# A fused attention and expert block: Pool normalises the exponentials of six tiles, the second tokens are only centred, and three engines get a new order

### What is the reference?

```python
def layernorm(x, eps=1e-5):                     # x: 4 x 256 tokens of 512
    return (x - mean(x)) / sqrt(var(x) + eps)

# 1. attention over 64 context rows: 32 heads of 16, 8 key groups of 4 heads
q = layernorm(x) @ w_q.T
k, v = ctx @ w_k.T, ctx @ w_v.T
s = einsum('bghnd,bgsd->bghns', q, k) / 4
p = softmax(where(mask, s, finfo.min), axis=-1)
x = x + tanh(g_xattn) * (einsum('bghns,bgsd->bghnd', p, v) @ w_out.T)

# 2. 64 experts of rank 8, the best 16 of each token
u = layernorm(x)
r = (u @ Wq_w.T) @ keys.T                        # 64 logits for each token
gate = softmax of the 16 largest logits, 0 elsewhere
z = (u @ A_w.T).reshape(64, 8) * gate
x = x + tanh(g_ffn) * (z @ B_w.T) * 2
```

### What was edited?

There are four parts, and new orders of the calls on all four engines.

1. For tiles 2 to 7 Pool multiplies each bank of exponentials (128x512, SBUF) by the reciprocals before PE transposes it. The widening, the transposes of the reciprocals, their copy and DVE's product are then left to tiles 0 and 1. The high and low parts of the attention output are taken from PSUM. The reciprocals are made in two halves for each tile and in two sets of buffers.
2. The second tokens are centred on DVE and not scaled. Their inverse deviation goes into the router's exponential as a scale, and into the factor of the gates.
3. The router reads its logits in PSUM and no longer copies them, and the sum of the gates is accumulated by the instruction that makes them.
4. DVE's chains (router, gate sums, second statistics) are cut into single calls, placed apart in its list.

```diff
+            def shares(t, j):                                   # Pool
+                pool.wait_ge(rden_ready, 2 * t + j // 2 + 1)
+                bank = bank_probs(t, j).rearrange("p g (h s) -> p g h s", s=CT)
+                each = rden[:, t % 2, 2 * (j // 2):2 * (j // 2) + 2, HG * (j % 2):HG * (j % 2 + 1)]
+                signal(pool.tensor_tensor(bank, bank, each.unsqueeze(3).to_broadcast([P, 2, HG, CT]), ALU.mult),
+                       share_done, SB * (t - FIRST_SHARED) + j + 1)
...
             root2(1)                                            # Pool's list
+            shares(2, 0)
...
+            shares(3, 3)
             keys_hi(2, 0)
...
             root2(2)
+            shares(4, 0)
...
             root2(3)
+            shares(5, 0)
...
             keys_hi(3, 0)
...
             def attention_hi(t):                                # ACT
-                act.copy(flat(attn_hi[:]), attn).then_inc(attn_hi_done, 1)
+                if t < FIRST_SHARED:
+                    act.wait_ge(attn_done, t + 1)
+                    act.copy(flat(attn_hi[:]), attn).then_inc(attn_hi_done, 1)
+                else:
+                    act.wait_ge(pv_ready, t + 1)
+                    act.copy(flat(attn_hi[:]), ps_m[0][:]).then_inc(attn_hi_done, 1)
...
-                act.activation(e_exp[:], logits[:], ACT.Exp, bias=neg_top[:]).then_inc(e_exp_done, 1)
+                act.activation(e_exp[:, 0, :], z_banks[t][1][:, ZB:ZB + E], ACT.Exp, bias=neg_top[:], scale=rstd2[:, t:t + 1])
+                act.activation(e_exp[:, 1, :], rest[:], ACT.Exp, bias=neg_top[:], scale=rstd2[:, t:t + 1]).then_inc(e_exp_done, 1)
...
-                    dve.reciprocal(rden[:], den[:]).then_inc(rden_ready, 1)      # DVE
+            def reciprocals(t, half_of):
+                dve.wait_ge(dve_step, sums_step[half_of])
+                of = slice(2 * half_of, 2 * half_of + 2)
+                dve.reciprocal(rden[:, t % 2, of, :], den[:, of, :]).then_inc(rden_ready, 1)
...
-                then(dve.tensor_copy(logits[:, 0, :], z_banks[t][1][:, ZB:ZB + E]))
-                then(dve.max(top[:, 0, :], logits[:, 0, :]))
-                then(dve.match_replace(part[:], top[:, 0, :], logits[:, 0, :], TAKEN))
-                then(dve.max(top[:, 1, :], part[:]))
+                counted(dve.max(top[:, 0, :], logits_of(t)), router_step)        # four calls now
+                counted(dve.match_replace(part[:], top[:, 0, :], logits_of(t), TAKEN), router_step)
+                counted(dve.max(top[:, 1, :], part[:]), router_step)
...
-                then(dve.tensor_tensor(gate[:], e_exp[:, 0, :], e_exp[:, 1, :], ALU.subtract))
-                then(dve.reduce_sum(gate_sum[:], gate[:], AX.X))
+                counted(dve.scalar_tensor_tensor(gates_of[:], e_exp[:, 0, :], 1.0, e_exp[:, 1, :], ALU.mult, ALU.subtract,
+                                                 accum_out=gate_sum[:, t:t + 1]), gate_step)
...
-                dve.tensor_scalar(xn2, x[:, t, :], mv2[:, 0:1], rstd2[:], ALU.subtract, ALU.mult) \
+                dve.tensor_scalar(xn2, x[:, t, :], mv2[:, t, 0:1], None, ALU.subtract).then_inc(xn2_ready, 1)
...
+                elif c % 2 == 0:                                # PE, transposes of the exponentials
+                    pe.wait_ge(share_done, SB * (t - FIRST_SHARED) + (2 if c == 0 else 4))
```

More of the change, by code:

```diff
@@ L415, in _ @@
             root2(1)
+            shares(2, 0)
+            shares(2, 1)
+            shares(2, 2)
+            shares(2, 3)
+            shares(3, 0)
+            shares(3, 1)
+            shares(3, 2)
+            shares(3, 3)
             keys_hi(2, 0)
@@ L429, in _ @@
             root2(2)
+            shares(4, 0)
+            shares(4, 1)
+            shares(4, 2)
+            shares(4, 3)
             values(2, 0)
@@ L432, in _ @@
             root2(3)
+            shares(5, 0)
+            shares(5, 1)
+            shares(5, 2)
+            shares(5, 3)
             keys_hi(3, 0)
@@ L445, in _ @@
             root2(4)
+            shares(6, 0)
+            shares(6, 1)
+            shares(6, 2)
+            shares(6, 3)
             values(3, 0)
@@ L448, in _ @@
             root2(5)
+            shares(7, 0)
+            shares(7, 1)
+            shares(7, 2)
+            shares(7, 3)
             root2(6)
@@ L692, in _ @@
             probs_T(3, 2)
+            probs_T(3, 3)
+            attention_hi(3)
+            tokens2_T(2)
+            normalise(3, 0)
             normalise(3, 1)
-            probs_T(3, 3)
-            attention(3)
             exps(4, 0)
+            tokens_T(3, 0)
             exps(4, 1)
-            attention_hi(3)
+            tokens_T(3, 1)
             router(2)
-            tokens_T(3, 0)
             exps(4, 2)
-            tokens_T(3, 1)
-            probs_T(4, 0)
[L704 to L709, removed]
+            exps(4, 3)
+            exps(5, 0)
+            gated_T(2)
+            queries(3, 0)
+            queries_beside_mask(3, 0)
+            tokens2_T(3)
+            queries(3, 1)
+            queries_beside_mask(3, 1)
+            exps(5, 1)
+            probs_T(4, 0)
             exps(5, 2)
             exps(5, 3)
[L712 to L715, removed]
+            queries(3, 2)
+            queries(3, 3)
+            probs_T(4, 1)
+            router(3)
             probs_T(4, 2)
             probs_T(4, 3)
-            queries_beside_mask(3, 1)
-            attention(4)
-            router(3)
             attention_hi(4)
+            queries_beside_mask(3, 2)
+            queries_beside_mask(3, 3)
             gated_T(3)
[L723 to L728, removed]
             probs_T(5, 0)
@@ L753, in _ @@
             router(5)
+            gated_T(5)
             probs_T(7, 0)
@@ new lines, in _, with after, counted, logits_of @@
+            router_step, gate_step, sum_step = [0], [0], [0]
+            def after(which):
+                dve.wait_ge(dve_step, which[0])
+            def counted(ins, which):
+                ins.then_inc(dve_step, 1)
+                step[0] += 1
+                which[0] = step[0]
+            def logits_of(t):
+                return z_banks[t][1][:, ZB:ZB + E]
+            def router_first(t):
+                dve.wait_ge(zb_ready, t + 1)
+                counted(dve.max(top[:, 0, :], logits_of(t)), router_step)
@@ new lines, in router_cut, with router_second, router_rest @@
+            def router_cut(t):
+                after(router_step)
+                counted(dve.match_replace(part[:], top[:, 0, :], logits_of(t), TAKEN), router_step)
+            def router_second(t):
+                after(router_step)
+                counted(dve.max(top[:, 1, :], part[:]), router_step)
+            def router_rest(t):
+                dve.wait_ge(rstd2_ready, t + 1)
+                dve.tensor_scalar(neg_top[:], top[:, 0, 0:1], rstd2[:, t:t + 1], -1.0, ALU.mult, ALU.mult)
+                after(router_step)
+                dve.match_replace(rest[:], top[:, 1, :], part[:], TAKEN).then_inc(top_done, 1)
@@ L1024, in _ @@
             softmax_sums(0, 3)
-            take_off(1, 0)
-            take_off(1, 1)
-            take_off(1, 2)
+            reciprocals(0, 0)
+            reciprocals(0, 1)
+            row_max(1, 0)
             queries(1, 0)
             queries(1, 1)
-            softmax_sums(1, 0)
-            row_max(1, 3)
-            attention(0)
-            take_off(1, 3)
-            attention_lo(0)
-            queries(1, 2)
+            take_off(1, 0)
+            row_max(1, 1)
+            scale_of_gates()
@@ L1036, in _ @@
+            row_max(1, 2)
+            attention(0)
+            take_off(1, 1)
+            tile_stats(2, 1)
+            attention_lo(0)
+            row_max(1, 3)
+            take_off(1, 2)
+            take_off(1, 3)
+            queries(1, 2)
+            queries(1, 3)
+            residual(0)
+            softmax_sums(1, 0)
+            stats_of_residual(0)
             softmax_sums(1, 1)
-            queries(1, 3)
+            variance_of_residual(0)
+            reciprocals(1, 0)
+            centre2(0)
@@ L1038, in _ @@
+            softmax_sums(1, 3)
             softmax_sums(1, 2)
-            softmax_sums(1, 3)
-            residual(0)
-            stats_of_residual(0)
+            reciprocals(1, 1)
+            batch_variance(2)
+            tokens2_T(0)
+            row_max(2, 0)
             row_max(2, 1)
-            tile_stats(3, 0)
-            normalise2(0)
-            row_max(2, 0)
             take_off(2, 0)
-            tokens2_T(0)
+            attention(1)
+            router_first(0)
+            router_cut(0)
@@ L1048, in _ @@
+            router_second(0)
+            router_rest(0)
+            attention_lo(1)
             row_max(2, 2)
-            attention(1)
+            gate(0)
             take_off(2, 1)
-            router(0)
-            attention_lo(1)
             gating(0)
+            tokens_T(2, 0)
             row_max(2, 3)
             take_off(2, 2)
```

(253 more changed lines are left out.)

445 lines of the change are left out of this document (188 added, 257 removed).

### What did one profiled run look like?

How to read it: one execution, slowest core, us unless ns; L and a number is a source line. 1 busy time by engine, 2 the same in 40 slices (tenths; PEclk the granted TensorE clock), 3 DMA queues, 4 the chain that set the end, 5 groups by cost and what they waited for, 6 DMA issues and landing times.

```text
span 180.4 us, 3610 instructions
## 1 busy us (share of the span) xinstructions
PE 164.5 (91%) x1320; PEld 145.5 (81%) x1320; DVE 157.0 (87%) x346; ACT 97.2 (54%) x180; POOL 69.4 (38%) x126
## 2 busy tenths in 40 slices
PE   5989968967779799999999999999999999999992
PEld 5979757956659598898799898987998889888971
DVE  1499999999959999999999999999999999849861
ACT  1189767587466537657368238725663375611210
POOL 7642889888889514840101028401010100101000
PEclk9999999999999999999999999999999999999999
DMA  5988103230010000100010000100100010000103
GB/s 198 274 300 352 59 25 133 98 131 29 0 62 0 0 4 0 58 4 0 0 60 4 0 0 25 37 0 0 60 4 0 2 62 0 4 0 0 58 0 116
DMA packets 5376, 9.72 MB, mean 54 GB/s; under 512 B 992, under 2 KB 1248, under 8 KB 5232
## 3 DMA queue, kind: packets, MB, share of 16 engines
q1 hardware_dynamic: 4496, 8.07, 12.7%
q10 hardware_dynamic: 864, 1.44, 2.2%
HBM read 7.41 MB, written 2.10 MB: 53 GB/s over the span
## 4 chain that ended last, share of the span: by engine, by line
PE 36%; DVE 12%; issue 1%; ACT 1%; POOL 0%; DVEq 0%; POOLq 0%
PE ps_m L231 6%; PE ps_m L233 5%; PE ps_m L232 5%; PE ps_t L1285 3%; PE ps_t L1222 3%; PE ps_m L1300 2%; PE ps_s L233 2%; PE ps_s L231 2%; PE ps_s L232 2%; PE ps_s L1266 1%; PE ps_s L1267 1%; DVE probs L834 1%; DVE smax L824 1%; DVE wq L918 1%; PE ps_s L1285 1%
## 5 line engine op out<-in xcount | busy, mean ns | idle before, releaser
L298 POOL TENSOR_SCALAR veps<-mv 128x1 f32<-128x1 f32 (+1 forms) x12 | 2.7, 226 | 58.1 <-DVE mv L912 56.9
L834 DVE TENSOR_TENSOR probs<-ps_s,smax 128x512 f32<-128x512 f32 x32 | 21.2, 681 | 0.3
L844 DVE TENSOR_REDUCE den<-probs 128x8 f32<-128x512 f32 x32 | 20.9, 675 | 0.4 <-ACT probs L502 0.3
L824 DVE TENSOR_REDUCE smax<-ps_s 128x8 f32<-128x512 f32 x32 | 21.1, 678 | 0.1
L1266 PE MATMUL ps_s<-kb_hi,q_both 128*128 128x256 f32 x64 | 17.7, 305 | 2.7 <-DVE q_both L784 1.0
L502 ACT ACTIVATE probs<-probs 128x512 f32<-128x512 f32 x32 | 19.0, 630 | 1.6 <-DVE probs L834 1.4
L231 PE MATMUL ps_m<-aw_hi,x2T_hi 128*128 128x288 f32 x56 | 17.2, 307 | 0.0
L508 ACT COPY pT<-ps_t 128x512 f32<-128x512 f32 x14 | 8.2, 587 | 16.0 <-PE ps_t L1285 15.9
L232 PE MATMUL ps_m<-aw_lo,x2T_hi 128*128 128x288 f32 x56 | 16.5, 295 | 0.0
L233 PE MATMUL ps_m<-aw_hi,x2T_lo 128*128 128x288 f32 x56 | 16.5, 295 | 0.0
L1267 PE MATMUL ps_s<-kb_lo,q_mask 128*128 128x256 f32 x64 | 16.2, 282 | 0.0
(11 more groups left out here) (177 smaller groups left out, 508.6 us busy)
## 6 DMA issues: line engine op xcount, KB each, us to landing
out_x<-x SPq DMA_DIRECT2D x8, 256.0 KB, 2.0
x<-in_x SPq DMA_DIRECT2D x3, 512.0 KB, 11.6
w_raw<-in_woT SPq DMA_DIRECT2D x1, 1024.0 KB, 11.1
w_raw<-in_aT SPq DMA_DIRECT2D x4, 256.0 KB, 3.1
w_raw<-in_bT SPq DMA_DIRECT2D x4, 256.0 KB, 3.0
wq<-in_wqT SPq DMA_DIRECT2D x2, 256.0 KB, 8.0
wq<-in_wqT ACTq DMA_DIRECT2D x2, 256.0 KB, 8.4
x<-in_x SPq DMA_DIRECT2D x1, 256.0 KB, 3.0
```

Of the source, the lines that this page charges most:

```text
L824: dve.reduce_max(smax[:, j, :], score_bank[j][:].rearrange("p (h s) -> p h s", s=CT), AX.X) \
L834: dve.tensor_tensor(bank_probs(t, j).rearrange("p g (h s) -> p g h s", s=CT), score_bank[j][:].rearrange("p (g h s) -> p g h s", g=2, s=CT ...
L844: ins = dve.reduce_sum(den[:, 2 * (j // 2):2 * (j // 2) + 2, (j % 2) * HG:(j % 2 + 1) * HG], bank_probs(t, j).rearrange("p g (h s) -> p g ...
```

### How long did it take before?

| | before |
|---|---|
| median of 3 runs | 182.07 us (182.04 to 183.2) |
| the profiled execution's own time, its span | 182.24 us, 180.4 us |
| PE busy | 164.5 us, 91% (1320 matmuls) |
| DVE busy | 157.0 us, 87% (346 instructions) |
| ACT busy | 97.2 us, 54% |
| Pool busy | 69.4 us, 38% |
| granted TensorE clock | full in all 40 slices |

### What was predicted before the run?

The prediction took DVE's list as the bound from 60 to 160 us, with PE close behind. It summed 182.1 - 6.3 (DVE work) - 2.5 (short waits and start) + 1.5 (late keys) to about 175 us, range 170.5 to 180.5.

### What happened to the run time?

The edit cost 1.3% of the run time.

| | before | after |
|---|---|---|
| median | 182.06 us (4 runs, 182.04 to 183.2) | 184.64 us (4 runs, 184.01 to 185.45) |
| ratio | | 1.0126, 95% interval 1.0098 to 1.0153 |
| the profiled execution's own time, its span | 182.24 us, 180.4 us | 185.45 us, 183.7 us |
| PE busy | 164.5 us (1320 matmuls) | 164.7 us (1296 matmuls) |
| DVE busy | 157.0 us | 148.3 us |

The kernel is slower by 1.3%, although DVE is busy for 8.7 us less. These are the same slices of the page, of the kernel after (4.6 us each); the last row is the granted TensorE clock, in tenths.

The account below looks back on a forecast made before the run.

Parts of the forecast that it names:

- perhaps 1 us: Before 60 us: the new order saves perhaps 1 us of the idle time there.
- I take DVE's list as the bound there, with PE close behind: From 60 to 160 us: DVE, busy for 94.9 of 100 us, sets the time; PE shows 99.2 us.
- 8.7 us against 6.3: On DVE: products, copies and gate sums removed, less the second reciprocals added, make 6.3 us net less work.
- The six products and eight copies: On DVE: six products of 0.688 us go (4.1 us), and eight logits copies of about 0.21 us (1.7 us).
- the second reciprocals: On DVE, each tile: two halves take an estimated 0.5 us together against 0.353 us for one, 1.2 us more.
- the sums of the gates: On DVE: eight sums of 0.21 us each go, 1.7 us less.
- hides slack: PE from 60 to 160 us: its pipelined busy time of 99.2 us was said to hide slack.
- gave back 1 to 2 us: At scores(4, 0) and scores(6, 0): PE waits for part of the late keys, which costs 1 to 2 us.
- 31 us were forecast for its multiplications: On Pool: 24 multiplications at 1.28 us each, 31 us in all, fit into its idle time.
- The strongest case against the forecast: Both batch boundaries: late keys stop PE up to 5 us each, DVE runs dry; gives back 10 us, 183 us or more.

### Why was the prediction wrong?

**The outcome.** 175 us were forecast and 184.64 us measured. The kernel became 2.6 us slower and not 7 us faster. Two things made this. A product moved to the start cost 3.7 us, which is more than the whole measured loss. The other 5.9 us of the miss are a gain from less work on DVE that did not come.

**The cause of the loss: the router's small product was moved ahead of the first queries.** The prediction priced the start only with "perhaps 1 us" of gain. In its new place the product waits for the small loads: PE stands for 3.1 us, and the clock that is granted to it is 1.2 GHz from 15.0 to 21.9 us. With this product and the first queries back in their old order the kernel took 180.89 us, 3.7 us less than the changed one and 0.7% less than the kernel before. With the product left in the new place, and 56 matmuls of no use put into the wait, the clock stayed full and the kernel took 183.06 us; so 1.6 us are the clock. The rest is the wait: executions with the product back whose clock was full, too, took 180.43 us, 2.6 us less.

The executions of the changed kernel say the same of the clock: two with 0.99 of it took 184.0 and 184.2 us, two with 0.98 took 185.1 and 185.5 us, and the profiled one, with 6.8 us at half the clock, is of the latter. Against 183.06 us these two pairs lost 1.1 and 2.2 us. The Trainium skill, "TensorE: Matmul & The Clock Gate", section Terms, puts the penalty at the throttled time times the share of the clock that is missing. By that, 6.8 us at half the clock would be an estimated 3.4 us. The measurement is 2.2 us, so here about two thirds of it lay on the path.

**The step that failed: "I take DVE's list as the bound there, with PE close behind", and a sum that turned DVE's work into time one for one.** DVE's busy time did fall, by more than forecast: 8.7 us against 6.3. Not all of its terms were right. The six products and eight copies went as priced (4.1 and 1.7 us), and the second reciprocals added 1.1 us (1.2 forecast), but the sums of the gates gave 1.2 us and not 1.7. Terms that the sum left out, by the durations of the instructions: the cheaper centring gave 0.8 us, the router's bias and the gates' factor took 0.9 us more, the low part of the attention output 0.8 us more. What matters more is that little of it became time. DVE's idle time rose from 23.4 to 35.4 us in the profiled executions, and with the router's product back it was still 31.0 us. So 7.6 of 8.6 us less work became idle time.

The sentence that PE's busy time "hides slack" was taken for an argument that PE had some. PE's slack can be worked out: each matmul is priced at the distance at which one follows another when none waits (0.232 us for 512 columns), and the sum is taken from the stretch. In the kernel before that leaves 6.0 us in the 118 us behind 60 us: PE was as full as DVE. Neither alone sets the time. In the kernel before, 4.1 us of DVE's work left out (its six products) gave 1.0 us, and 3.7 us of PE's left out (16 matmuls) gave 1.1 us, or 1.6 us in the best executions. In the changed kernel with the router's product back, the same cut on PE gave 1.7 us, and 4.1 us more on DVE cost 2.2 us. So a us on one engine was worth a quarter to about a half of a us; the sum had one for one.

PE's list shows where the gain stayed. The change takes only 2.6 us from PE's pace, 24 transposes. With the router's product back, PE's slack ahead of 60 us fell from 16.1 to 12.9 us, and behind 60 us it rose from 6.0 to 10.8 us. That adds up to a gain of 1.0 us, and the last result did end 0.9 us earlier (177.0 against 177.9 us). So the new order gained more than the forecast 1 us in the first part, once the product is out of the way, and lost 4.8 us behind it, where the prediction gave back 1 to 2 us.

**Pool's part was judged nearly right.** 31 us were forecast for its multiplications and 25.0 us measured, since one took 1.04 and not 1.28 us. The prediction gave back 1 to 2 us for the waits. With the router's product back and the multiplications left out the kernel took 0.5 us less at full clock (180.06 against 180.89 us in the medians). In the changed kernel the keys came late at one boundary only, and PE stood for 1.1 us:

```profile
PE ps_s L1369 <- POOL kb_lo L338: 1.1, 1, 1.1
```

At the second boundary it did not wait for them. The strongest case against the forecast, 5 us at each, was thus named with a wrong mechanism, and that its time of 183 us or more came true was luck.

**The holes in DVE at the batch boundaries were a symptom.** They look like the cost: 5 and 4 us in the trace. With the router's product back, the keys of batches 2 and 3 left out and the scores of tiles 4 and 6 taken up to 10 us earlier, the kernel took 180.3 us in the one execution at full clock, as without (180.4 us), and 181.84 us in the median. DVE's idle time stayed at 31 us and only moved, to where it waits for PE later. That PE's own list of transposes, projections and expert outputs fills that time in whatever order is the likely reason; it was not isolated.

**What stays open.** Which waits between the engines turn a full us on one of them into a quarter or a half was not isolated, nor which of the new waits make up the 4.8 us that PE lost behind 60 us. It was not tried whether another order of the same calls brings PE's slack there, 10.8 us in the kernel with the product back, down to the 6.0 us of before. If it did, that would be an estimated 4.8 us, the difference of the two. What relieving DVE gives in the changed kernel was not run either: there work was only added to it.

### What carries over to other kernels?

Before a sum by one engine's work, count the other full engine at its pace: distance of successive starts times the number of instructions, not busy time. Where both are full, price a relief of one at a fraction (a quarter to a half here), and take away a few us of each alone to learn it. In a new order, look first at each call that moved ahead of the loads it waits for, since such a wait at the start went to the end almost whole here (4.3 of 4.9 us), and on PE it cost a second time through the clock (1.6 us).

### What did the runs show of the hardware?

- The clock fell without a long stop: PE was idle for 3.1 us, and 1.2 GHz were granted for 6.8 us in the profiled execution; executions with 0.99 of the clock took about 1.1 us less. Matmuls of no use in the wait kept the clock at 2.4 GHz. Executions differ in this: with the router's product back it was between 0.978 and 1.0 of full over the span, and the times between 180.36 and 182.03 us. In the profiled one of them the clock was at 1.2 GHz from 22.1 us for 3.4 us, behind a stop of only 0.6 us; in the profiled one with more DVE work, with stops of 0.8 and 0.9 us at the same place, it did not fall.
- Pool multiplied 128x512 fp32 values in place by a broadcast operand in 1.04 us; its subtraction of two full operands into fp32r took 1.28 us in the same kernel. The Trainium skill, "GPSIMD Engine Reference", section 3.1 Elementwise — side-by-side cycle accounting, has about 2.6 cycles for each element with two inputs, an estimated 1.11 us at 1.2 GHz. The one is a little below it, the other above.
- A DVE instruction that accumulates its output has a second record of 81 ns behind it. Together with it the gates and their sum took 0.33 us, where two instructions took 0.48 us.
